# Adding routed expert rows into DRAM by accumulating scatters, in place of a gather and a weighted sum on VectorE

## Chip, cores, metric

One core of one Trainium2 chip. The metric is the device time in microseconds of one execution; the lower, the better.

## The reference

A vision tower of depth one on 32 images: 36 patches and a class token each, so 37 tokens by 32 images, width D = 192. Patches are normed and embedded; an attention-like block of two long convolutions with softmax gates is added; then a mixture of experts with a residual. The last step is the one that the change touches:

```python
scores = jnp.sqrt(jax.nn.softplus(flat @ gate_w))
_, indices = jax.lax.top_k(scores + gate_bias, K)          # K = 2 of E = 8
weights = jnp.take_along_axis(scores, indices, axis=1)
weights = weights / jnp.clip(weights.sum(axis=-1, keepdims=True), 1e-06)
y = _expert(flat, w1s, w2s, w3s)                           # the shared expert
...
return (y + routed).reshape(B, T, D)                       # routed: sum of weight * expert(x)
...
h = h + _L0_ffn_ref(_layernorm(h, axis=-1), ...)
```

`_expert` is `silu(min(x W1, 10)) * clip(x W3, -10, 10) @ W2`, with 768 hidden columns.

## The kernel before

The tokens lie in TILES = 10 tiles of 128 rows (5 per half batch; the fifth of each half has 80 real rows). `h_tok` in SBUF holds the residual, `u_tok` the normed tokens. Up to about 280 us the kernel embeds the patches and does the convolution block; meanwhile the weights of nine experts (shared first) stream through a ring `stage` and are split into a high and a low float16 half by ScalarE (`split_high`) and GpSimd (`split_low`, L378 to L392).

**The shared phase** (s = 0 to 9) runs the shared expert over the ten token tiles. On PE each tile is `up` for two halves of the hidden columns, the transposes of the hidden halves (`turn_h`, L1220), the transposes of the next tile's input (`turn_x`, L1200) and `down`. VectorE does `clip`, `hidden` and `low` (L936, L944, L950), adds the down product to `h_tok` (`add_y`, L960) and copies half of the transposed hidden values (`copy_ha`, L955). Between the tiles VectorE works off the router, piece by piece, by the table `router(s, hh)`: the slots of the tokens (`token_slots`, last line L911, raises `slots_ready`) after (2, 1), the tables of places (`tile_places`, to L921) after (3, 1) and the mixing weights `wk` (`token_weights`, L923 to L932) after (4, 1).

GpSimd goes through `split_low` for all but the last three chunks, puts a number of the row's own place beside each token row (L405), waits for `slots_ready`, and writes the token rows to their slots in the DRAM buffer `x_rows` by ten indirect DMAs (`scatter`, L398), one per tile. It waits for all of them, changes the place column (L412), splits the last three chunks, and sends the ten scatters of the second choice. A token has so two rows in `x_rows`, grouped by expert in ROUTED = 26 tiles of 128; a row carries 512 half-words of the token and one word, the row of `y_rows` that its result belongs to.

**The routed phase** (s = 10 to 35) is software-pipelined in the same way with the weights of the tile's expert, in two written-out pieces and a hardware loop. SyncE waits for all 20 scatters and loads a tile's rows (`load_x`, L319) two tiles ahead. GpSimd per tile: `take_at(i + 2)` (L426) takes the row numbers out of the loaded tile, once its transposes are done, once the store of tile i - 1 has landed; this lets SyncE load the tile after the next. Then `store_y(i)` (L431), an indirect DMA that writes the down product of tile i from `ybuf` to its rows of `y_rows` in DRAM. `ybuf` has two halves, filled by VectorE's `copy_y` (L965).

**The end.** SyncE waits for the last stores, gathers the two rows of each token back to SBUF by ten DMAs (L337); VectorE adds them to `h_tok` with their weights (20 operations, L1030); SyncE writes each finished tile to the output (L343), token-major rows of 768 bytes at eight positions by sixteen images.

Of the kernel before, what the change touches and what calls it, by code (L numbers as in the profile page):

```python
# [12 lines left out]
P = 128  # L13
# [38 lines left out]
XW = ROW // 2 + 1  # L52
# [23 lines left out]
def build(nc, xtok, pos, ident, steps, w_in, g1, b1, rows, cls, wlin_m, wlin_t, chan_m, chan_t,  # L76
          hp_m, hp_t, wout_m, wout_t, gate_m, gate_t, gate_b, tables, upper, w1, w3, w2, out):
    with ExitStack() as ctx:
# [15 lines left out]
        def cut(tensor, dt=F32):  # L94
# [23 lines left out]
        y_at = sb("y_at", [P, 4, 1], I32)  # L118
        g1_sb = sb("g1_sb", [P, FC])
# [65 lines left out]
        gathered = slots[:, 0:TILES * TOPK * D].rearrange("p (t k n) -> p t k n", t=TILES, k=TOPK)  # L185
# [34 lines left out]
        y_rows = nc.dram_tensor("y_rows", [(TOPK * TILES + ROUTED) * P, D], F32).ap()  # L220
# [3 lines left out]
         habs_ready, hsum_ready, xf_turned, xf_copied, shift_ps, shift_set, wc_ready, first_added,  # L224
# [6 lines left out]
         lo_done, h_turned, ha_copied, hb_copied, down_done, y_copied, summed, id16_set, diag_ready,  # L231
         v_base, conv_ready, s_turned, h0_ready, wl_hi, wl_lo, u_hi, u_lo) = (sem(name) for name in """
            s_small s_front s_out ones_set dve_c act_c pool_c wg_ready win_exp hw_ready habs_ready
            hsum_ready xf_turned xf_copied shift_ps shift_set wc_ready first_added cols_ready
# [6 lines left out]
            ha_copied hb_copied down_done y_copied summed id16_set diag_ready v_base conv_ready  # L241
# [5 lines left out]
        s_gather = [sem(f"s_gather{t}") for t in range(TILES)]  # L247
# [48 lines left out]
        def _(sp):  # L296
# [38 lines left out]
            for t in range(TILES):  # L335
                n = min(LT, L - (t % TH) * LT) * BH
                sp.dma_start(gathered[0:n, t, :, :],  # L337
                             y_rows[0:TOPK * TILES * P, :].rearrange("(k t p) n -> p t k n", k=TOPK, t=TILES)[0:n, t, :, :]).then_inc(s_gather[t], 16)
# [9 lines left out]
        def _(pool):  # L348
# [12 lines left out]
            pool.tensor_copy(blank[:, :, XW - 1], tab[:, T_PAD:T_PAD + ROUTED]).then_inc(blank_set, 1)  # L361
# [43 lines left out]
            link(pool.tensor_copy(xr_words[:, :, XW - 1], tab[:, T_ID:T_ID + TILES]))  # L405
# [6 lines left out]
            link(pool.tensor_scalar(xr_words[:, :, XW - 1], xr_words[:, :, XW - 1], float(TILES * P), None, ALU.add))  # L412
# [6 lines left out]
            def take_at(i):  # L419
# [216 lines left out]
        def _(dve):  # L636
# [286 lines left out]
            def token_weights():  # L923
# [7 lines left out]
                for k in range(TOPK):  # L931
                    link(dve.tensor_tensor(wk[:, k, :], wk[:, k, :], gr[:, 3, :], ALU.mult))  # L932
# [40 lines left out]
            def router(s, hh):  # L973
# [15 lines left out]
                elif (s, hh) == (4, 1):  # L989
# [11 lines left out]
            def tiles(s0, n, stored=None):  # L1001

                for i in range(n):
# [5 lines left out]
                    else:  # L1009
                        copy_y(s - 1, 1 - par, 16 * ((i - 1) // 2 + (0 if stored is None else stored)))  # L1010
# [6 lines left out]
            copy_y(NT - 1, 1, 16 * (ROUTED // 2 - 1))  # L1017

            for t in range(TILES + 1):

                for k in range(TOPK):
                    a = t - k
                    if not 0 <= a < TILES:
                        continue
# [351 lines left out]
```

## Time and profile before

| | us |
|---|---|
| median of 3 runs | 555.66 (555.57 to 557.04) |
| the profiled execution | 554.35 |
| its span in the trace | 552.5 |
| PE busy | 399.2 (72%) |
| VectorE (DVE) busy | 377.8 (68%) |
| ScalarE (ACT) busy | 229.6 (42%) |
| GpSimd (POOL) busy | 171.9 (31%) |
| DMA, mean over the span | 74 GB/s, 41.03 MB |

Times inside the kernel are counted from the start of the span. The profiled execution lies 1.85 us above its span, which is what lies around it. Busy times say little here, since the kernel has stages with different limits; the rows that matter are those of a few places, and of the chain of work that ended last. DVE is VectorE, ACT ScalarE, POOL GpSimd, SP SyncE, and PEld the weight load of PE. A landing time is that from the issue of a DMA to its completion.

### The profile page before, as it was taken

The page shows a single profiled execution, that of the slowest core. Times are in us where ns is not written, and L with a number is a line of the kernel's source. Part 1 is how long each engine was busy: PE and PEld are TensorE (multiplying, and loading weights), DVE is VectorE, ACT ScalarE, POOL GpSimd, SP SyncE. Part 2 cuts the span into 40 slices and gives each one's busy share as a digit, 9 for nine tenths or more (in the row PEclk, how much of TensorE's full clock was granted, in tenths as well). Part 3 has the DMA queues.
Part 4 walks back from the last instruction along what each step waited for, and adds up shares of the span by engine and source line. Part 5 has one row for each costly group of instructions (what it writes and reads, how often), then busy time and mean ns, then how long its engine had stood idle before and what let it go on. Part 6 is the DMA issues. An engine that isn't in the chain of part 4 may idle for free.

```text
span 552.5 us, 8519 instructions
## 1 busy us (share of the span) xinstructions
PE 399.2 (72%) x2694; PEld 281.3 (51%) x2695; DVE 377.8 (68%) x725; ACT 229.6 (42%) x430; POOL 171.9 (31%) x136
## 2 busy tenths in 40 slices
PE   2991389985494695039473659799999999899950
PEld 2991223333383484015451536577776777677640
DVE  3938825406999999982648787876666666666644
ACT  1346424435542344000543437354554555455520
POOL 4050202100099989200004457850111211121120
PEclk9997555555598699555676888999999999999995
DMA  8570290200002666400003333020111111111006
GB/s 257 189 187 1 60 246 20 65 16 1 1 1 86 190 194 196 118 1 0 1 0 100 114 86 104 30 80 30 42 45 35 42 36 40 37 34 40 24 23 198
DMA packets 29996, 41.03 MB, mean 74 GB/s; under 512 B 4187, under 2 KB 22443, under 8 KB 29963
## 3 DMA queue, kind: packets, MB, share of 16 engines
q1 hardware_dynamic: 27754, 35.60, 22.3%
q0 software_dynamic: 2208, 4.99, 2.6%
q8 instruction: 20, 0.33, 0.3%
q14 instruction: 14, 0.11, 0.1%
HBM read 31.26 MB, written 9.32 MB: 73 GB/s over the span
## 4 chain that ended last, share of the span: by engine, by line
PE 32%; DVE 9%; POOL 6%; issue 5%; ACT 2%; DMA 2%; SPq 0%; DVEq 0%; POOLq 0%
PE ps L1036 27%; PE ps L1220 4%; POOL x_rows L398 3%; PE ps L1200 1%; DVE run L892 1%; POOL slots L392 1%; DVE h_tok L1030 1%; DMA slots<-y_rows 1%; DVE gs L909 1%; POOL slots L391 1%; DVE gs L880 1%; DVE u_tok L825 1%; DVE front L944 1%; ACT front L587 0%; DMA y_rows<-front,y_at 0%
## 5 line engine op out<-in xcount | busy, mean ns | idle before, releaser
L1036 PE MATMUL ps<-slots,front 128*128 (+6 forms) x1572 | 243.2, 308 | 16.0 <-DVE slots L813 10.9
L1036 PEld LDWEIGHTS ps<-slots,front 128*128 128x128 f16 (+1 forms) x1572 | 162.0, 113 | 67.2 <-issue 24.2
L391 POOL TENSOR_TENSOR slots<-stage,slots 64x768 f16<-64x768 f32 x18 | 49.4, 2747 | 173.2 <-ACT slots L465 172.3
L950 DVE TENSOR_TENSOR front<-front 128x384 f16<-128x384 f32 x72 | 43.7, 606 | 42.4 <-ACT front L587 42.4
L392 POOL TENSOR_TENSOR slots<-stage,slots 128x768 f16<-128x768 f32 (+1 forms) x27 | 56.7, 2099 | 19.9 <-ACT slots L467 17.9
L581 ACT ACTIVATE front<-ps 128x384 f32<-128x384 f32 x72 | 35.1, 487 | 63.9 <-PE ps L1036 62.4
L1036 PE MATMUL ps<-front,slots 128*128 128x192 f32 (+1 forms) x160 | 39.8, 396 | 28.9 <-DVE slots L813 28.9
L587 ACT ACTIVATE front<-front 128x384 f16<-128x384 f32 x72 | 37.6, 523 | 53.9 <-DVE front L944 52.4
L1220 PE MATMUL ps<-id,front 128*128 128x128 f16 x432 | 36.4, 221 | 25.0 <-DVE front L950 20.8
L936 DVE TENSOR_SCALAR front<-ps 128x384 f32<-128x384 f32 x72 | 39.8, 553 | 19.8 <-PE ps L1036 19.7
L1036 PEld LDWEIGHTS ps<-front,slots 128*128 128x128 f32 (+1 forms) x160 | 29.3, 220 | 37.7 <-issue 37.7
L431 POOL DMA_INDIRECT y_rows<-front,y_at x26 | 25.4, 975 | 73.0 <-DVE front L965 73.0
L944 DVE SCALAR_TENSOR_TENSOR front<-front 128x384 f32<-128x384 f32 x72 | 41.1, 571 | 9.9 <-ACT front L581 4.9
L1036 PE MATMUL ps<-slots 128*128 128x320 f16 (+3 forms) x144 | 44.4, 468 | 4.6 <-DVE slots L743 4.6
L801 DVE SCALAR_TENSOR_TENSOR slots<-slots,hp_m_sb 128x800 f32<-128x800 f32 (+29 forms) x55 | 46.9, 852 | 0.0
L1220 PEld LDWEIGHTS ps<-id,front 128*128 128x128 f16 x432 | 28.1, 98 | 36.3 <-DVE front L950 24.1
L801 DVE SCALAR_TENSOR_TENSOR slots<-slots,hp_t_sb 128x400 f32<-128x400 f32 (+29 forms) x55 | 42.4, 771 | 0.0
L465 ACT ACTIVATE slots<-stage 128x1536 f16<-128x1536 f32 x18 | 26.3, 1475 | 24.0 <-DMA stage<-in_w 24.0
L1036 PEld LDWEIGHTS ps<-slots 128*128 128x128 f16 (+3 forms) x144 | 15.2, 137 | 33.6 <-issue 28.1
L597 ACT ACTIVATE front<-ps 128x768 f16<-128x768 f16 x36 | 29.0, 805 | 2.9 <-PE ps L1220 2.9
L426 POOL CAST y_at<-front 128x1 int32<-128x1 f32 x26 | 5.9, 227 | 65.0 <-PE ps L1200 62.7
L477 ACT ACTIVATE std<-std 128x5 f32<-128x5 f32 x8 | 1.6, 205 | 54.0 <-DVE std L666 54.0
(194 smaller groups left out, 471.4 us busy)
## 6 DMA issues: line engine op xcount, KB each, us to landing
stage<-in_w SPq DMA_DIRECT2D x18, 384.0 KB, 3.4
stage<-in_w SPq DMA_DIRECT2D x36, 192.0 KB, 4.0
stage<-in_w SPq DMA_DIRECT2D x9, 576.0 KB, 4.5
slots<-in_xtok SPq DMA_DIRECT2D x10, 384.0 KB, 4.6
x_rows<-slots SPq DMA_DIRECT2D x1, 3341.0 KB, 16.8
front<-x_rows SPq DMA_DIRECT2D x26, 128.5 KB, 2.1
slots<-y_rows SPq DMA_DIRECT2D x8, 192.0 KB, 4.2
out<-h_tok SPq DMA_DIRECT2D x8, 96.0 KB
```

What stands on the lines that cost most here:

```text
L391: link(pool.tensor_tensor(w[64:P, 2, :], stage[64:P, r, I:2 * I], w[64:P, 2, :], ALU.subtract))
L392: pool.tensor_tensor(w[:, 1, :], stage[:, r, 0:n], w[:, 0, :], ALU.subtract).then_inc(lo_split, 1)
L465: act.activation(w[:, 0:3:2, :], stage[:, r, :].rearrange("p (a n) -> p a n", a=2), ACT.Copy).then_inc(hi_split, 1)
L581: act.activation(sg[:, hh, :], ps[:, hh, 0:HI], ACT.Silu).then_inc(silu_done, 1)
L587: act.activation(hhl[:, hh, 0, :], hid[:, hh, :], ACT.Copy).then_inc(hi_done, 1)
L597: act.activation(hT[:, par, 1, :], psum16(5, 2 * HI), ACT.Copy).then_inc(hb_copied, 1)
L801: ins = dve.scalar_tensor_tensor(out=y[m][:, :, o:REAL], in0=v[m][:, :, 0:REAL - o], scalar=hp[m][:, i, j:j + 1], in1=y[m][:, :, o:REAL], ...
L936: dve.tensor_scalar(uc[:, hh, :], ps[:, 2 + hh, 0:HI], LIMIT, -LIMIT, ALU.min, ALU.max).then_inc(clip_done, 1)
L944: dve.scalar_tensor_tensor(out=hid[:, hh, :], in0=sg[:, hh, :], scalar=SILU_LIMIT, in1=uc[:, hh, :], op0=ALU.min, op1=ALU.mult).then_inc(h ...
L950: dve.tensor_tensor(hhl[:, hh, 1, :], hid[:, hh, :], hhl[:, hh, 0, :], ALU.subtract).then_inc(lo_done, 1)
L1036: return pe.matmul(o, lhsT, rhs, start=first, stop=last, skip_group_check=True)
L1220: last = pe.transpose(psum16(4 + hh, 2 * HI)[:, a * P:(a + 1) * P], hhl[:, hh, :, :].rearrange("p a n -> p (a n)")[:, a * P:(a + 1) * P], ...
```

## The change

The mixing weight now travels with the row. A row of `x_rows` has one word more (`X_WT`), GpSimd fills it from `wk` before each round of scatters, and for that `token_weights` is moved from after (4, 1) to after (3, 0) in the router's table and raises `w_ready`. In the routed phase GpSimd takes the weight out of the loaded tile beside the row numbers, and VectorE multiplies by it as it copies the down product (`tensor_scalar` for `tensor_copy`). The buffer `y_rows` becomes `acc_rows`, with one row per token; padding rows have rows of their own behind. After the shared phase GpSimd writes all of `h_tok` there in one DMA and waits for it. The routed rows are then added by indirect DMAs with `compute_op=ALU.add`, each of which waits until the one before has landed. At the end, ten copies go from `acc_rows` to the output, DRAM to DRAM. The gather, its buffer and the twenty VectorE operations are gone.

```diff
@@ sync @@
-                    sp.wait_ge(at_copied, s0 + i - TILES + 1)
+                    sp.wait_ge(at_copied, 2 * (s0 + i - TILES + 1))
                     load_x(s0 + i + 2, i % 2)
...
             for par in range(2):
                 sp.wait_ge(s_y[par], 8 * ROUTED)
-            for t in range(TILES):
-                n = min(LT, L - (t % TH) * LT) * BH
-                sp.dma_start(gathered[0:n, t, :, :],
-                             y_rows[...][0:n, t, :, :]).then_inc(s_gather[t], 16)
             for hb in range(HB):
                 for j in range(TH):
                     n = min(LT, L - j * LT)
-                    sp.wait_ge(summed, hb * TH + j + 1)
+                    at = (hb * TH + j) * P
                     sp.dma_start(out[hb * BH:(hb + 1) * BH, j * LT:j * LT + n, :].rearrange("b l e -> l b e"),
-                                 h_tok[0:n * BH, hb * TH + j, :]).then_inc(s_out, 16)
+                                 acc_rows[at:at + n * BH, :].rearrange("(l b) e -> l b e", b=BH)).then_inc(s_out, 16)
@@ gpsimd @@
-            link(pool.tensor_copy(xr_words[:, :, XW - 1], tab[:, T_ID:T_ID + TILES]))
+            link(pool.tensor_copy(xr_words[:, :, X_AT], tab[:, T_ID:T_ID + TILES]))
+            pool.wait_ge(w_ready, TOPK)
+            link(pool.tensor_copy(xr_words[:, :, X_WT], wk[:, 0, :]))
             pool.wait_ge(slots_ready, 1)
             pool.wait_ge(rows_cleared, 16)
             for t in range(TILES):
                 scatter(0, t)
             pool.wait_ge(s_scatter, 16 * TILES)
-            link(pool.tensor_scalar(xr_words[:, :, XW - 1], xr_words[:, :, XW - 1], float(TILES * P), None, ALU.add))
+            link(pool.tensor_copy(xr_words[:, :, X_WT], wk[:, 1, :]))
...
                     pool.wait_ge(s_y[(i - 3) % 2], 16 * ((i - 3) // 2 + 1))
-                pool.tensor_copy(y_at[:, i % 4, :], xs_words[:, i % 2, XW - 1:XW]).then_inc(at_copied, 1)
+                pool.tensor_copy(y_wt[:, i % 4, :], xs_words[:, i % 2, X_WT:XW]).then_inc(at_copied, 1)
+                pool.tensor_copy(y_at[:, i % 4, :], xs_words[:, i % 2, X_AT:X_WT]).then_inc(at_copied, 1)
 
             def store_y(i):
                 pool.wait_ge(y_copied, TILES + i + 1)
-                pool.wait_ge(at_copied, i + 1)
-                pool.indirect_dma_start(y_rows, bass.IndirectOffsetOnAxis(y_at[:, i % 4, :], 0), ybuf[:, i % 2, :], None).then_inc(s_y[i % 2], 16)
+                pool.wait_ge(at_copied, 2 * i + 2)
+                if i > 0:
+                    pool.wait_ge(s_y[(i - 1) % 2], 16 * ((i - 1) // 2 + 1))
+                pool.indirect_dma_start(acc_rows, bass.IndirectOffsetOnAxis(y_at[:, i % 4, :], 0), ybuf[:, i % 2, :], None,
+                                        compute_op=ALU.add).then_inc(s_y[i % 2], 16)
 
             take_at(0)
             take_at(1)
+            pool.wait_ge(y_copied, TILES)
+            pool.dma_start(acc_rows[0:TILES * P, :].rearrange("(t p) n -> p t n", p=P), h_tok[:, :, :]).then_inc(acc_begun, 16)
+            pool.wait_ge(acc_begun, 16)
@@ vector @@
                 for k in range(TOPK):
-                    link(dve.tensor_tensor(wk[:, k, :], wk[:, k, :], gr[:, 3, :], ALU.mult))
+                    dve.tensor_tensor(wk[:, k, :], wk[:, k, :], gr[:, 3, :], ALU.mult).then_inc(w_ready, 1)
...
-            def copy_y(s, par, n_stored):
+            def copy_y(s, par, wt, n_stored, n_at):
                 dve.wait_ge(down_done, s + 1)
                 at_least(dve, s_y[par], n_stored)
-                dve.tensor_copy(ybuf[:, par, :], ps[:, 7, 0:D]).then_inc(y_copied, 1)
+                at_least(dve, at_copied, n_at)
+                dve.tensor_scalar(ybuf[:, par, :], ps[:, 7, 0:D], y_wt[:, wt, :], None, ALU.mult).then_inc(y_copied, 1)
...
-                elif (s, hh) == (4, 1):
+                elif (s, hh) == (3, 0):
                     token_weights()
...
-            for t in range(TILES + 1):
...
-                    dve.scalar_tensor_tensor(out=h_tok[0:n, a, :], in0=gathered[0:n, a, k, :], scalar=wk[0:n, k, a:a + 1], in1=h_tok[0:n, a, :],
-                                             op0=ALU.mult, op1=ALU.add).then_inc((first_added, summed)[k], 1)
```

**GpSimd at the first round of scatters.** The names: `front<-tab` fills the column of row numbers, `front<-wk` the weights, and `x_rows<-front` is a scatter. Of the kernel before:

```order
L405 COPY front<-tab 128x10 [waits xlo_ready,lo_split]
L398 DMA x_rows<-front,slot_i 3328x257 [waits rows_cleared,slots_ready,pool_c]
L398 DMA x_rows<-front,slot_i 3328x257 x9
L412 TENSOR_SCALAR front<-front 128x10 [waits s_scatter]
L391 TENSOR_TENSOR slots<-stage,slots 64x768 [waits hi_split,s_w0,pool_c]
```

Of the changed kernel:

```order
L401 COPY front<-tab 128x10 [waits xlo_ready,lo_split]
L403 COPY front<-wk 128x10 [waits w_ready,pool_c]
L394 DMA x_rows<-front,slot_i 3328x258 [waits rows_cleared,slots_ready,pool_c]
L394 DMA x_rows<-front,slot_i 3328x258 x9
L410 COPY front<-wk 128x10 [waits s_scatter]
```

All twenty scatters, and what stands between them, are now behind a wait for `w_ready`.

**VectorE between the slots and the weights.** `slot_i<-slot_f` is the end of `token_slots`, `clip` is L936 before and L942 now, `hidden` L944 and L950, `low` L950 and L956. Of the kernel before:

```order
L911 CAST slot_i<-slot_f 128x20 [waits dve_c]
L936 TENSOR_SCALAR front<-ps 128x384 [waits up_done]
L944 SCALAR_TENSOR_TENSOR front<-front 128x384 [waits lo_done,clip_done,silu_done]
L950 TENSOR_TENSOR front<-front 128x384 [waits hi_done]
L936 TENSOR_SCALAR front<-ps 128x384 [waits up_done]
```

Of the changed kernel:

```order
L956 TENSOR_TENSOR front<-front 128x384 [waits hi_done]
L932 TENSOR_TENSOR gs<-gs 128x80
L933 TENSOR_REDUCE wk<-gs 128x10 [waits dve_c]
L932 TENSOR_TENSOR gs<-gs 128x80 [waits dve_c]
L933 TENSOR_REDUCE wk<-gs 128x10 [waits dve_c]
L934 TENSOR_TENSOR gr<-wk 128x10 [waits dve_c]
L935 TENSOR_SCALAR gr<-gr 128x10 [waits dve_c]
L936 RECIPROCAL gr<-gr 128x10 [waits dve_c]
L938 TENSOR_TENSOR wk<-wk,gr 128x10 [waits dve_c]
L938 TENSOR_TENSOR wk<-wk,gr 128x10
L942 TENSOR_SCALAR front<-ps 128x384 [waits up_done]
```

The nine operations on the weights stand between the first `low` behind the slots and the `clip` that followed it; before, they came after the second half of tile 4.

## Rows read from the trace of the kernel before

**Rows 1.** The page: chain that ended last, shares of the span

```profile
PE 32%; DVE 9%; POOL 6%; issue 5%; ACT 2%; DMA 2%; SPq 0%; DVEq 0%; POOLq 0%
```

**Rows 2.** Timeline of POOL: start us, length us, what, idle before and releaser

```profile
328.36 0.20 POOL L405 COPY front<-tab 128x10 f32<-128x10 f32 x1
329.79 1.22 POOL L398 DMA_INDIRECT x_rows<-front,slot_i  x1 [1.23 <-issue]
...
354.53 1.07 POOL L398 DMA_INDIRECT x_rows<-front,slot_i  x1 [0.28 <-POOL slots L392]
...
366.44 0.90 POOL L398 DMA_INDIRECT x_rows<-front,slot_i  x1 [0.30 <-issue]
```

**Rows 3.** The chain in order of time, at the start of the routed phase

```profile
366.44 2.31 DMA x_rows<-front,slot_i
368.76 2.00 DMA front<-x_rows
370.81 0.40 PE ps L1200 x4
```

**Rows 4.** Timeline of PE around two idle stretches and at 370 us

```profile
331.19 0.57 PE L1220 MATMUL ps<-id,front 128*128 128x128 f16 x6 [5.00 <-DVE front L950]
331.55 3.40 PE L1036 MATMUL ps<-slots,front 128*128 128x384 f16 x10
...
335.17 1.79 PE L1036 MATMUL ps<-slots,front 128*128 128x384 f16 x10
...
346.32 0.51 PE L1220 MATMUL ps<-id,front 128*128 128x128 f16 x6 [2.02 <-DVE front L950]
...
370.81 0.40 PE L1200 MATMUL ps<-id,front 128*128 128x128 f16 x4 [0.43 <-DMA front<-x_rows]
```

**Rows 5.** Timeline of DVE: end of the slots, the tile after, the weights

```profile
328.70 0.18 DVE L911 CAST slot_i<-slot_f 128x20 int32<-128x20 f32 x1
...
331.05 0.55 DVE L936 TENSOR_SCALAR front<-ps 128x384 f32<-128x384 f32 x1
...
340.59 0.23 DVE L926 TENSOR_TENSOR gs<-gs 128x80 f32<-128x80 f32 x1
...
342.33 0.37 DVE L932 TENSOR_TENSOR wk<-wk,gr 128x10 f32<-128x10 f32 x2
```

**Rows 6.** By stage: length, PE, PEld, DVE, ACT, POOL busy, PE's clock, DMA share, GB/s

```profile
326.20:331.20 5.00, 0.01 (x1) 0.01 (x1) 4.21 (x8) 1.18 (x3) 3.52 (x3) 1.00 0.79 211
331.60:334.90 3.30, 3.30 (x14) 1.57 (x12) 2.55 (x8) 2.62 (x3) 2.59 (x3) 0.50 0.52 177
345.00:347.90 2.90, 1.58 (x14) 1.13 (x15) 2.81 (x3) 0.37 (x1) 2.74 (x3) 1.00 0.00 0
376.20:519.50 143.30, 135.87 (x1273) 101.75 (x1271) 94.12 (x189) 75.65 (x142) 26.60 (x46) 1.00 0.13 37
```

**Rows 7.** Timeline of POOL in the routed phase

```profile
376.97 0.19 POOL L426 CAST y_at<-front 128x1 int32<-128x1 f32 x1 [5.00 <-PE ps L1200]
...
464.49 0.98 POOL L431 DMA_INDIRECT y_rows<-front,y_at  x1 [2.77 <-DVE front L965]
467.83 0.18 POOL L426 CAST y_at<-front 128x1 int32<-128x1 f32 x1 [2.36 <-DMA y_rows<-front,y_at]
470.55 0.98 POOL L431 DMA_INDIRECT y_rows<-front,y_at  x1 [2.53 <-DVE front L965]
```

**Rows 8.** DMA issues: tiles, engine, operation, count, KB each, us to landing

```profile
front<-x_rows SPq DMA_DIRECT2D x26, 128.5 KB, 2.1
y_rows<-front,y_at POOLq DMA_INDIRECT x26, 2.3
```

**Rows 9.** Timeline at the end: DVE, POOL and the queue of SP

```profile
532.23 0.95 POOL L431 DMA_INDIRECT y_rows<-front,y_at  x1 [4.74 <-DVE front L965]
...
535.08 0.36 DVE L965 COPY front<-ps 128x192 f32<-128x192 f32 x1 [2.66 <-PE ps L1036]
535.71 0.95 POOL L431 DMA_INDIRECT y_rows<-front,y_at  x1 [2.53 <-DVE front L965]
538.09 4.96 SPq L337 DMA_DIRECT2D slots<-y_rows  x10
```

**Rows 10.** The issues of the output on SP: ns min/median/max, first and last start

```profile
L343 SPq DMA_DIRECT2D out<-h_tok x10: 591/617/819, 543.1 to 549.5; - x10
```

**Rows 11.** By stage at the end, columns as in rows 6

```profile
539.90:545.00 5.10, 0.00 (x0) 0.00 (x0) 2.98 (x9) 0.00 (x0) 0.00 (x0) 0.50 0.96 269
547.00:551.00 4.00, 0.00 (x0) 0.00 (x0) 1.87 (x6) 0.00 (x0) 0.00 (x0) 0.50 0.51 162
```

More of the change, by code:

```diff
@@ L51 @@
 ROW = 4 * P
-XW = ROW // 2 + 1
+X_AT, X_WT = ROW // 2, ROW // 2 + 1
+XW = ROW // 2 + 2
 SLOT = 6 * I + 2 * IC * D
@@ L118, in build @@
         y_at = sb("y_at", [P, 4, 1], I32)
+        y_wt = sb("y_wt", [P, 4, 1])
         g1_sb = sb("g1_sb", [P, FC])
@@ L184, in build @@
         assert ROUTED * XW <= SLOT
-        gathered = slots[:, 0:TILES * TOPK * D].rearrange("p (t k n) -> p t k n", t=TILES, k=TOPK)
         front = sb("front", [P, 8832])
@@ L219, in build @@
         x_rows = nc.dram_tensor("x_rows", [ROUTED * P, XW], F32).ap()
-        y_rows = nc.dram_tensor("y_rows", [(TOPK * TILES + ROUTED) * P, D], F32).ap()
+        acc_rows = nc.dram_tensor("acc_rows", [(TILES + ROUTED) * P, D], F32).ap()
         (s_small, s_front, s_out, ones_set, dve_c, act_c, pool_c, wg_ready, win_exp, hw_ready,
-         habs_ready, hsum_ready, xf_turned, xf_copied, shift_ps, shift_set, wc_ready, first_added,
+         habs_ready, hsum_ready, xf_turned, xf_copied, shift_ps, shift_set, wc_ready,
          cols_ready, emb_ready, emb_read, var_ready, std_ready, utok_ready, uT_ready, u_ready, z_ready,
@@ L230, in build @@
          hi_split, lo_split, x_turned, x_copied, up_done, silu_done, clip_done, h_ready, hi_done,
-         lo_done, h_turned, ha_copied, hb_copied, down_done, y_copied, summed, id16_set, diag_ready,
+         lo_done, h_turned, ha_copied, hb_copied, down_done, y_copied, acc_begun, w_ready, id16_set, diag_ready,
          v_base, conv_ready, s_turned, h0_ready, wl_hi, wl_lo, u_hi, u_lo) = (sem(name) for name in """
             s_small s_front s_out ones_set dve_c act_c pool_c wg_ready win_exp hw_ready habs_ready
-            hsum_ready xf_turned xf_copied shift_ps shift_set wc_ready first_added cols_ready
+            hsum_ready xf_turned xf_copied shift_ps shift_set wc_ready cols_ready
             emb_ready emb_read var_ready std_ready utok_ready uT_ready u_ready z_ready z_copied
@@ L240, in build @@
             lo_split x_turned x_copied up_done silu_done clip_done h_ready hi_done lo_done h_turned
-            ha_copied hb_copied down_done y_copied summed id16_set diag_ready v_base conv_ready
+            ha_copied hb_copied down_done y_copied acc_begun w_ready id16_set diag_ready v_base conv_ready
             s_turned h0_ready wl_hi wl_lo u_hi u_lo""".split())
@@ L246, in build @@
         s_y = [sem(f"s_y{j}") for j in range(2)]
-        s_gather = [sem(f"s_gather{t}") for t in range(TILES)]
         block = ctx.enter_context(nc.Block())
@@ L360, in _ @@
             pool.wait_ge(blank_set, 1)
-            pool.tensor_copy(blank[:, :, XW - 1], tab[:, T_PAD:T_PAD + ROUTED]).then_inc(blank_set, 1)
+            pool.tensor_scalar(blank[:, :, X_AT], tab[:, T_PAD:T_PAD + ROUTED], float(TILES * P), None, ALU.subtract).then_inc(blank_set, 1)
             pool.wait_ge(blank_set, 2)
@@ L1009, in tiles @@
                     else:
-                        copy_y(s - 1, 1 - par, 16 * ((i - 1) // 2 + (0 if stored is None else stored)))
+                        copy_y(s - 1, 1 - par, (i - 1) % 4, 16 * ((i - 1) // 2 + (0 if stored is None else stored)),
+                               2 * i + (0 if stored is None else 4 * stored))
                     copy_ha(s, par)
@@ L1016, in _ @@
             tiles(NT - 2, 2, stored=(ROUTED - 2) // 2)
-            copy_y(NT - 1, 1, 16 * (ROUTED // 2 - 1))
-            for t in range(TILES + 1):
[L1021 to L1024, printed above, removed]
-                    if k == 0:
-                        dve.wait_ge(s_gather[a], 16)
-                    else:
-                        dve.wait_ge(first_added, a + 1)
-                    n = min(LT, L - (a % TH) * LT) * BH
-                    dve.scalar_tensor_tensor(out=h_tok[0:n, a, :], in0=gathered[0:n, a, k, :], scalar=wk[0:n, k, a:a + 1], in1=h_tok[0:n, a, :],
-                                             op0=ALU.mult, op1=ALU.add).then_inc((first_added, summed)[k], 1)
+            copy_y(NT - 1, 1, (ROUTED - 1) % 4, 16 * (ROUTED // 2 - 1), 2 * ROUTED)
         @block.tensor
```

1 line of the change is left out of this document (removed).

## Prediction, made before the changed kernel was run

> **What bounds the kernel now.** I read the page's chain of work first, then the timelines of the engines at the two places where that chain leaves PE, then the table by stages.
>
> By shares, PE holds 32% of the chain and GpSimd 6% [rows 1]. GpSimd is busy for a third of the span, and yet a stage is its own: the routed phase cannot start before twenty scatters have landed. The first scatter starts at 329.79, 0.91 us after the slots are ready at 328.88 (328.70 + 0.18) [rows 2, 5]; the second round starts at 354.53 and its last scatter at 366.44 [rows 2]. It lands 2.31 us later, the rows of the first routed tile are loaded in 2.00 us, and PE, which needs them for its transposes, has waited 0.43 us [rows 3, 4]. So GpSimd's chain and the shared phase on PE end together at 370.4 to 370.8. So there is no slack: what makes GpSimd start later than 329.79 comes out at 370.8 in full.
>
> From 376.2 to 519.5 PE is busy for 135.87 of 143.30 us at full clock [rows 6]: 24 tiles, 5.97 us each. VectorE is busy for 94.12 and GpSimd for 26.60 of it; both have room, if nothing makes them wait for long.
>
> The end is a row of steps with nothing beside them. The last down product is copied at 535.08, its store starts at 535.71, and SyncE's gathers start at 538.09, when it has landed [rows 9]. The DMA engines are then 0.96 busy [rows 11], the sums and the output follow, and the span ends at 552.5: 14.4 us after the last store has landed.
>
> **The scatters start later.** Now all of them wait for `w_ready`. VectorE raises it after `token_weights`, which stands where `clip` started at 331.05 [rows 5]. Its nine operations took from 340.59 to 342.70 (342.33 + 0.37), 2.11 us; so the weights are ready at 331.05 + 2.11 = 333.16. GpSimd answers (at most 0.27, as for the last store, at 535.71 after a copy that ended at 535.44 [rows 9]), copies the column (0.20, as L405 [rows 2]), and starts the scatter after the 0.28 to 0.91 us that stood ahead of the first scatters of the two rounds [rows 2, 5]. That is 333.9 to 334.5; since 0.27 and 0.28 both hold the start of a DMA, I count 0.1 less and take 334.1, 4.3 us later than before. Behind it everything on GpSimd is in a row (scatters, three splits, scatters), the one operation at L412 is replaced by one of its size, and SyncE's load waits for the last landing. **+4.3** (4.0 to 4.6). The 2.11 us leave VectorE's work after (4, 1), so the shared phase on PE ends where it did; PE now stops at 370.4 and has its rows at 370.76 + 4.3 = 375.1.
>
> **The clock.** PE then stands still for 4.7 us. Earlier it stood still for 5.00 us up to 331.19; after that the granted clock was 0.50 (the lower level, 1.2 GHz) for 3.3 us, and ten matmuls took 3.40 us, which take 1.79 at 1.00 (2.4 GHz) [rows 4, 6]. After 2.02 us of rest, at 346.32, the clock stayed at 1.00 [rows 4, 6]. 4.7 is near the first of these. The release came with a VectorE operation in both, and here it comes with a load, which PE can't tell. I take one such group of slow matmuls, 3.40 - 1.79 = **+1.6**; its bounds are 0 and 1.9 (the 3.3 us, with six transposes among them).
>
> **The opening write.** After `take_at(1)`, at 376.97 + 0.19 [rows 7], here some 6 us later, GpSimd issues one DMA of 983 KB (1280 rows) and waits for it. No row shows how long GpSimd needs for it. Bounds: 0.98 us as for a store of 128 rows [rows 7], or ten times that. The data takes 983 KB at 162 to 269 GB/s [rows 11], 3.7 to 6.1 us, and a landing 2. At most 18 us. Who waits? `take_at(2)`, which releases the load of tile 14, and the first store. VectorE needs the first store landed only when it copies the third product, about 19 us after the write begins (three tiles of 5.97 and the rest of one). So **0**; hidden by two tiles of PE's work, and at the upper bound a few us would show.
>
> **The routed phase.** A tile's store now waits for the one before to land. Before, `take_at` already waited for just that, one place earlier in the queue: at 467.83 it started 3.34 us after the store at 464.49, released by the landing, and the next store at 470.55 was still released by VectorE [rows 7]. So the wait is new only for the last two stores. GpSimd's second small copy costs 0.2 us of its idle time. VectorE's multiply has the size of its copy (0.36 us [rows 9]), and with one register instruction more for the extra wait it stays within the 49 us in which VectorE is idle there. Stores queue up only if landing, two small copies and a start (L + 0.9, L being the landing time) are over 5.97, from **L = 5.1 us** on. **0**.
>
> **How long does an adding scatter take to land?** No row has one. Below: the 2.3 us of the plain store [rows 8], since the addition may be done in passing. Above: the same with a whole load behind it, 2.3 + 2.1 = 4.4 [rows 8], since the row must be fetched from DRAM first. The fetch may run beside the read of the source and pays the fixed part of a DMA only once, so I take the middle, **L = 3.3**. The Trainium skill (DMA: Bandwidth & Descriptors, Rules for kernel authors) says that an accumulating DMA reads its destination and writes it later; no row here can show it, and taken as two full trips one behind the other it would give the upper bound and the rival below.
>
> **The end.** All times here as in the trace before; the delays above are added last. The second-last store starts at 532.23 and lands at 535.5, in time for the last one, ready at 535.71 plus 0.05 for the operand of the multiply. That one lands at 535.8 + 3.3 = 539.1. Ten copies follow. Their issue takes 0.62 us each [rows 10], and the last one before started at 549.5, 3.0 us ahead of the end [rows 10]: 0.1 + 9 x 0.63 + 3.0 = 8.7. Counted by data: 909 KB at the 162 GB/s of the output alone [rows 11] take 5.6 us, and with the 2.1 us of a small load's landing around them [rows 8] and 0.1 it is 7.8. Both hold; I take 8.7, and 0.3 for reading DRAM in place of SBUF. End at 539.1 + 9.0 = 548.1, against 552.5: **-4.4** (bounds: L = 2.3 and 7.8 give -6.6; L = 4.4, where the last store must wait for the one before, and a source at half the rate give about +2).
>
> The output moves at a DMA share of 0.51, half of the sixteen engines, at 162 GB/s, while the gather had 0.96 and 269 GB/s [rows 11]. Its outer dimension is eight positions, in both kernels. The Trainium skill (DMA: Bandwidth & Descriptors, Anatomy of one DMA) gives 2.0 us plus the bytes at 436 GB/s for a transfer; by that the copies would be an estimated 4.1 us and the end 4.9 us earlier. The trace disagrees: the rate here is 162.
>
> **Sum** against the profiled execution: 554.35 + 4.3 + 1.6 - 4.4 = 555.9. It stands 1.3 us below the median of the runs, so the median becomes 555.66 + 1.5 = **557.2**. A difference of 0.3%, 1.7 us, is about the least that a measurement of this kernel can tell from none.
>
> **Rivals.**
> 1. *The clock does not fall* (the rest of 4.7 us is too short, as that of 2.02 us was). For it: 4.7 is below 5.00. Against: it is far nearer to it. The sum is then -0.1: 555.6. Chance 0.17, no change.
> 2. *The adding scatter is two trips, and the last two stand in a row.* L = 4.4: the second-last lands at 536.6, the last starts at 536.9 and lands at 541.3, and the end is at 550.3 to 551.3 with slower copies from DRAM; the sum is 4.3 + 1.6 - 2.2 = +3.7, up to +4.7: 559.4 to 560.4. It decides from L = 3.5, where a store lands after its follower is ready (535.76 - 532.23). For: the destination must be read. Against: reads can overlap. Chance 0.20, slower.
> 3. *The stores become the bound of the routed phase.* From L = 5.1 every us more costs 26. With L = 6 it is 26 x 0.9 = 23 us, less the slack of two tiles: about 570. For: nothing but that the operation has no row. Against: L would be over twice the plain 2.3. Chance 0.06, slower.
> 4. *The end is much shorter:* the copies, no longer tied to SBUF partitions and free of the gather's traffic, use all engines, 909 KB at 269 GB/s in 3.4 us, and with L = 2.3 the end is at 538.1 + 6.5 = 544.6, -7.9: the sum is -2.0, 553.7. For: the gather had that rate. The fit of the Trainium skill above points the same way. Against: the output pattern keeps its outer eight, and ten issues of 0.62 us take 6.2 alone. Chance 0.08, faster.
>
> My own case has the remaining 0.49, with a range of its own from 555 to 559: its two parts lie on both sides of the 1.7 us, 0.27 no change and 0.22 slower.
>
> **Numbers.** Faster: rival 4 and a little of 1, 0.10. No change: 0.27 and 0.15 of rival 1, 0.42. Slower: 0.22, 0.20 and 0.06, 0.48. The range leaves out rivals 3 and 4 and goes down to my sum with the clock kept and L = 2.3 (4.3 - 5.4 = -1.1, 554.6) with 0.3 us for the bounds of the first term, 554.3, and up to the bounds of rival 2 with a scatter round that starts at its latest, 561.0.
>
> **What would show it.** In the profile of the changed kernel: the first scatter at about 334.1 instead of 329.79, and released by the column `front<-wk`; PE idle for about 4.7 us ahead of the transposes of the first routed tile, with the row loads as its releaser, and a clock of 0.50 behind it; the stretch between that and the last down product as long as before but for that clock; a landing time of 3 to 3.5 us for the adding scatters, none of which has its follower waiting; 8.5 to 9.5 us from the last landing to the end at a DMA share of 0.5. I am wrong if the scatters start before 333, if the landing is above 5, or if the copies out of DRAM move at another rate than 160 GB/s.

## The result, and the profile after

| | before | after |
|---|---|---|
| median, us | 555.98 (4 runs, 555.57 to 557.04) | 561.17 (4 runs, 560.30 to 563.26) |
| the profiled execution | 554.35 | 563.26 |
| its span | 552.5 | 561.4 |

The change makes the kernel slower by 5.2 us, a ratio of 1.0096 (95% interval 1.0064 to 1.0128). The forecast was 557.2 with a range of 554.3 to 561.0: the measured median lies 0.2 us above it.

The two profiled executions differ by 8.9 us, more than the medians, and part of that is not the change's. The profiled execution of the changed kernel is the longest of its four; that of the kernel before is shorter than all four in the table. VectorE is 3.3 us late already in the second layer norm at 60 us, and the slots are ready 2.94 us later (331.82 against 328.88), ahead of anything that the change touches. I therefore count from the slots in each trace, and take totals from medians.

GpSimd from the last copy ahead of the scatters to the last scatter, timeline of the changed kernel (start us, length us, what, idle before and its releaser), as in [rows 2]:

```profile
331.30 0.20 POOL L401 COPY front<-tab 128x10 f32<-128x10 f32 x1
336.12 0.20 POOL L403 COPY front<-wk 128x10 f32<-128x10 f32 x1 [4.62 <-DVE wk L938]
337.05 1.18 POOL L394 DMA_INDIRECT x_rows<-front,slot_i  x1 [0.73 <-POOL front L403]
...
362.24 1.02 POOL L394 DMA_INDIRECT x_rows<-front,slot_i  x1 [0.28 <-POOL slots L388]
...
374.16 0.90 POOL L394 DMA_INDIRECT x_rows<-front,slot_i  x1 [0.30 <-issue]
```

GpSimd rests for 4.62 us with the weights on VectorE as the releaser. The first scatter is 5.23 us behind the slots, where it was 0.91. The first round and the splits then take 25.19 us to the start of the second, where they took 24.74.

PE at the same place, timeline of the changed kernel, as in [rows 4]:

```profile
370.67 1.79 PE L1031 MATMUL ps<-slots,front 128*128 128x384 f16 x10
378.55 0.61 PE L1195 MATMUL ps<-id,front 128*128 128x128 f16 x4 [6.09 <-DMA front<-x_rows]
378.95 3.09 PE L1031 MATMUL ps<-slots,front 128*128 128x192 f16 x18
381.83 0.85 PE L1215 MATMUL ps<-id,front 128*128 128x128 f16 x6
382.47 2.42 PE L1031 MATMUL ps<-slots,front 128*128 x10
```

And the stretch behind the rest as one stage (length, PE, PEld, DVE, ACT, POOL busy, PE's clock, DMA share, GB/s):

```profile
378.60:384.00 5.40, 5.40 (x34) 4.50 (x35) 1.47 (x3) 1.01 (x2) 0.32 (x2) 0.52 0.09 24
```

PE rests for 6.09 us in place of 0.43, and runs the next three groups at the lower clock: 3.09, 0.85 and 2.42 us for groups that take 1.65, 0.50 and 1.79 at the full one, 2.4 us lost.

GpSimd in the routed phase and at the end, timeline of the changed kernel, as in [rows 7] and [rows 9]; the first line is the opening write:

```profile
390.11 1.04 POOL L440 DMA_DIRECT2D acc_rows<-h_tok  x1 [2.59 <-DVE h_tok L966]
...
462.98 1.57 POOL L433 DMA_INDIRECT acc_rows<-front,y_at  x1 [2.17 <-DVE front L972]
466.55 0.18 POOL L424 COPY y_wt<-front 128x1 f32<-128x1 f32 x1 [2.00 <-DMA acc_rows<-front,y_at]
466.68 0.18 POOL L425 CAST y_at<-front 128x1 int32<-128x1 f32 x1
469.06 1.57 POOL L433 DMA_INDIRECT acc_rows<-front,y_at  x1 [2.20 <-DVE front L972]
...
542.92 1.55 POOL L433 DMA_INDIRECT acc_rows<-front,y_at  x1 [4.15 <-DVE front L972]
547.62 1.54 POOL L433 DMA_INDIRECT acc_rows<-front,y_at  x1 [3.15 <-DVE front L972]
```

The last down product of PE, its scaled copy on DVE and the output on SP's queue, same timeline:

```profile
543.94 2.96 PE L1031 MATMUL ps<-slots,front 128*128 x18 [1.05 <-ACT front L603]
546.93 0.42 DVE L972 TENSOR_SCALAR front<-ps,y_wt 128x192 f32<-128x192 f32 x1 [3.82 <-PE ps L1031]
551.22 7.29 SPq L339 DMA_DIRECT2D out<-acc_rows  x10
```

The instructions of the adding store and of the output copies (ns min/median/max, first and last start), and the landing time of the store, as in [rows 8, 10]:

```profile
L433 POOL DMA_INDIRECT acc_rows<-front,y_at x26: 1542/1567/1652, 396.1 to 547.6; - x26
L339 SPq DMA_DIRECT2D out<-acc_rows x10: 635/660/805, 551.2 to 557.8; - x10
DMA to landing us min/median/max: 3.4/3.5/4.6
```

An adding store holds GpSimd for 1.57 us where a plain one took 0.98, and lands after 3.5 us where that took 2.3. GpSimd often waits for the landing in `take_at`, but each store in these rows is still released by VectorE. The opening write held GpSimd for 1.04 us and landed after 5.2. The last down product came under the lower clock as well (2.96 us for 18 matmuls, at a granted clock of 0.54; 1.74 at 1.00 before). From the start of the last store to the end of the span it is 13.8 us, where it was 16.8.

So, counted in the two traces, the 8.9 us are: 2.9 that lie ahead of the slots, 4.3 by which the scatters start later behind them, 0.5 more in the scatters and what stands between them, 2.4 of slow clock behind the rest, about 0.6 in the routed phase and 1.2 at the last down product, less 3.0 saved from the last store's start to the end.

### The profile page after: what moved, and what is told of

Same layout as the page of the kernel before. It is cut to its first block and busy times, and to the rows that moved or that the text cites. A ratio compares the mean times of both kernels' runs of the same rounds, so it can differ in the third digit from the quotient of the medians.

```text
span 561.4 us, 8549 instructions
## 1 busy us (share of the span) xinstructions
PE 408.4 (73%) x2694; PEld 287.6 (51%) x2695; DVE 373.6 (67%) x705; ACT 229.7 (41%) x430; POOL 197.3 (35%) x164
## 5 line engine op out<-in xcount | busy, mean ns | idle before, releaser
L1031 PE MATMUL ps<-slots,front 128*128 (+6 forms) x1572 | 249.7, 314 | 16.3 <-DVE slots L819 11.5
L1031 PEld LDWEIGHTS ps<-slots,front 128*128 128x128 f16 (+1 forms) x1572 | 165.9, 115 | 69.6 <-issue 28.0
L956 DVE TENSOR_TENSOR front<-front 128x384 f16<-128x384 f32 x72 | 43.2, 600 | 48.1 <-ACT front L593 48.1
L433 POOL DMA_INDIRECT acc_rows<-front,y_at x26 | 40.8, 1571 | 49.6 <-DVE front L972 49.2
L942 DVE TENSOR_SCALAR front<-ps 128x384 f32<-128x384 f32 x72 | 39.8, 552 | 19.8 <-PE ps L1031 19.6
L950 DVE SCALAR_TENSOR_TENSOR front<-front 128x384 f32<-128x384 f32 x72 | 41.1, 571 | 9.9 <-ACT front L587 4.8
L424 POOL COPY y_wt<-front 128x1 f32<-128x1 f32 x26 | 8.5, 328 | 66.2 <-DMA acc_rows<-front,y_at 45.4
L1085 PE MATMUL ps<-id_sb,u_tok 128*128 128x128 f32 x20 | 8.6, 429 | 22.0 <-DVE u_tok L743 17.9
```

The lines of the kernel that those rows point to most:

```text
L433: pool.indirect_dma_start(acc_rows, bass.IndirectOffsetOnAxis(y_at[:, i % 4, :], 0), ybuf[:, i % 2, :], None, compute_op=ALU.add).then_inc ...
L942: dve.tensor_scalar(uc[:, hh, :], ps[:, 2 + hh, 0:HI], LIMIT, -LIMIT, ALU.min, ALU.max).then_inc(clip_done, 1)
L950: dve.scalar_tensor_tensor(out=hid[:, hh, :], in0=sg[:, hh, :], scalar=SILU_LIMIT, in1=uc[:, hh, :], op0=ALU.min, op1=ALU.mult).then_inc(h ...
L956: dve.tensor_tensor(hhl[:, hh, 1, :], hid[:, hh, :], hhl[:, hh, 0, :], ALU.subtract).then_inc(lo_done, 1)
L1031: return pe.matmul(o, lhsT, rhs, start=first, stop=last, skip_group_check=True)
```

## The experiments

Each difference below is between medians, against the runs of the kernel before on the same chip, unless it names another.

**The wait alone.** The kernel before, with nothing of the change but the moved weights and the wait for them.

```diff
+            pool.wait_ge(w_ready, TOPK)
             link(pool.tensor_copy(xr_words[:, :, XW - 1], tab[:, T_ID:T_ID + TILES]))
...
-                elif (s, hh) == (4, 1):
+                elif (s, hh) == (3, 0):
                     token_weights()
```

> The kernel before with one thing of the change: the weights move to after (3, 0) and GpSimd waits for them ahead of the first scatter. Theory (the cost of the change is the late start of the scatters and the slow clock behind PE's rest): first scatter 4.3 us later, 2 to 3 us more from PE at the lower clock, so 6 to 7.5 us above the kernel before. Rival (the cost lies in the routed phase, in adding stores that wait for one another): at most 1.5 us above before.

Measured 563.56 against 555.88, ratio 1.0141 (1.0116 to 1.0165): **+7.7 us**, just above the 6 to 7.5 expected. PE's timeline:

```profile
377.96 0.61 PE L1201 MATMUL ps<-id,front 128*128 128x128 f16 x4 [6.11 <-DMA front<-x_rows]
378.36 3.09 PE L1037 MATMUL ps<-slots,front 128*128 128x192 f16 x18
381.24 0.85 PE L1221 MATMUL ps<-id,front 128*128 128x128 f16 x6
381.88 2.41 PE L1037 MATMUL ps<-slots,front 128*128 x10
```

It reproduces PE's rest and the slow groups of the changed kernel without any of its stores. The wait costs more than the whole change does; what else the change does must be a gain.

**The wait, with PE kept at work.** As above, and 48 (in a second kernel 96) transposes into the free bank 6 ahead of PE's wait for the first routed rows; the second kernel has `range(24)`.

```diff
                 else:
+                    at_least(pe, x_copied, s + 1)
+                    for r in range(12):
+                        for a in range(4):
+                            pe.transpose(psum16(6, ROW)[:, a * P:(a + 1) * P], xr[:, s, a * P:(a + 1) * P], id16[:, :])
                     turn_loaded(s + 1, 0, 16)
```

> As the wait alone, and PE does 48 transposes of 128 columns into a free bank ahead of its wait for the first routed rows, 2.6 us at full clock in a rest of some 5 us, so that no rest is longer than about 2.5 us. Theory: the granted clock stays at 1.00 there and the run is 2 to 3 us below the wait alone. Rival (the rest costs only itself, the clock is noise): equal to the wait alone within 0.7 us, or slower by the transposes.

> The wait alone with 96 transposes in PE's rest (5.5 us at full clock of some 6 us; 48 left 3.4 us of rest, and the clock still fell). Theory: the clock stays at 1.00 behind them, and the run is 2.2 to 3 us below the wait alone, about 561, which leaves the bare delay of some 5 us above the kernel before. Rival (48 already took what there was to take): as with 48, 561.9, or slower.

With 48: 561.92, +6.0 over the kernel before, 1.6 less than the wait alone. My expectation was half wrong: a rest of 3.36 us remained, and the clock still fell (the first two groups behind it took 3.08 and 0.71 us, the third 1.79 again). With 96: 560.16, ratio 1.0075 (1.0054 to 1.0097), **+4.2**, 3.5 less than the wait alone, more than the 2.2 to 3 expected. PE's timeline with 96:

```profile
370.07 5.52 PE L1272 MATMUL ps<-id,front 128*128 128x128 f16 x96
376.43 0.40 PE L1201 MATMUL ps<-id,front 128*128 128x128 f16 x4 [0.84 <-DMA front<-x_rows]
376.67 1.65 PE L1037 MATMUL ps<-slots,front 128*128 128x192 f16 x18
378.15 0.50 PE L1221 MATMUL ps<-id,front 128*128 128x128 f16 x6
378.49 1.79 PE L1037 MATMUL ps<-slots,front 128*128 x10
```

The three groups are back at 1.65, 0.50 and 1.79 us. So the wait is two costs: some 4.2 us of delay, and 3.5 in the medians that PE's work in its rest gives back. Of the 3.5 the traces tie 2.4 to the slow groups behind the rest. The remainder is not settled: in the wait alone the last down product took 2.44 us, here 1.84, and in the trace of the wait alone the slots were ready 2.0 us later (331.21 against 329.25), ahead of anything that the two kernels do differently. Both differ from execution to execution.

**The change without the wait.** The changed kernel, the weights at (4, 1), and a column of the tables in their place in both rounds of scatters: this kernel leaves out the mixing weights and scales each routed row by 0 or 1.

```diff
-            pool.wait_ge(w_ready, TOPK)
-            link(pool.tensor_copy(xr_words[:, :, X_WT], wk[:, 0, :]))
+            link(pool.tensor_copy(xr_words[:, :, X_WT], tab[:, T_REAL:T_REAL + TILES]))
...
-            link(pool.tensor_copy(xr_words[:, :, X_WT], wk[:, 1, :]))
+            link(pool.tensor_copy(xr_words[:, :, X_WT], tab[:, T_REAL:T_REAL + TILES]))
...
-                elif (s, hh) == (3, 0):
+                elif (s, hh) == (4, 1):
                     token_weights()
```

> The changed kernel with a column of the tables in place of the weights (the routed rows are scaled by 0 or 1, not by their weights), the weights back at (4, 1), no wait for them. Theory: all that is left is the shorter end, so 2 to 4 us below the kernel before, 7 to 8 below the changed one. Rival (adding stores cost in the routed phase): at or above the kernel before.

Measured 554.05, ratio 0.9970 (0.9955 to 0.9985): **-1.8 us**, just short of the 2 to 4 expected, and clearly not above the kernel before. The end, timeline:

```profile
533.08 1.55 POOL L432 DMA_INDIRECT acc_rows<-front,y_at  x1 [4.15 <-DVE front L971]
537.42 1.54 POOL L432 DMA_INDIRECT acc_rows<-front,y_at  x1 [2.79 <-DMA acc_rows<-front,y_at]
540.97 7.30 SPq L339 DMA_DIRECT2D out<-acc_rows  x10
```

With the clock at its full level the last product is ready at 536.29, but its store starts at 537.42, released by the landing of the store before: 4.34 us from start to start, of which the landing is about 3.5 and the way from there to the next start the rest. By the plain kernel's 0.27 us from copy to store it would have started at 536.56: 0.9 us lost. The other three kernels with adding stores whose last down product took 1.74 us show the same, 4.27 to 4.37 us from start to start with the landing as the releaser. Where that product was slow, as in the profiled changed kernel, it hides this wait. From the start of the last down product to the end it is 17.2 us here, where it was 19.2: 2.0 saved.

**Plain stores.** The changed kernel without `compute_op=ALU.add`; this kernel leaves out the additions, and each row keeps what was written there last.

> The changed kernel with plain scatters in place of adding ones (each row of the output keeps what was written there last, the additions are left out). Theory (adding costs only its landing, at the end): landing 2.3 us in place of 3.5, so 1 to 2 us below the changed kernel, and the routed phase as long as before. Rival (the adding stores hold the routed phase): more than 3 us below it.

Measured 558.54, ratio to the kernel before 1.0054 (1.0032 to 1.0076), 2.6 below the changed kernel. Stores land in 2.3 us again, the last starts 3.48 us after its forerunner, released by VectorE, and the end is 12.6 us from its start. The expectation of 1 to 2 was low. The landing (1.2) and the wait for the forerunner (up to 0.9) make up to 2.1 of it. The last down product ran at full clock here (1.74 us) and not in the profiled changed kernel, and the slow groups behind the rest cost less here; whether that makes up the remainder of the medians is not shown.

The adding stores cost nothing in the routed phase. From its first transposes to the last down product it takes 164.8 us here, and 164.7 in the next kernel, which has adding stores and a rest as long ahead of it.

That pair shows one thing more. PE's timeline here:

```profile
377.42 0.61 PE L1194 MATMUL ps<-id,front 128*128 128x128 f16 x4 [6.04 <-DMA front<-x_rows]
377.82 3.09 PE L1030 MATMUL ps<-slots,front 128*128 128x192 f16 x18
380.70 0.82 PE L1214 MATMUL ps<-id,front 128*128 128x128 f16 x6
381.35 1.81 PE L1030 MATMUL ps<-slots,front 128*128 x10
```

And in the next kernel, two copies for the output:

```profile
376.68 0.61 PE L1193 MATMUL ps<-id,front 128*128 128x128 f16 x4 [6.12 <-DMA front<-x_rows]
377.08 3.09 PE L1029 MATMUL ps<-slots,front 128*128 128x192 f16 x18
379.96 0.69 PE L1213 MATMUL ps<-id,front 128*128 128x128 f16 x6
380.49 1.79 PE L1029 MATMUL ps<-slots,front 128*128 x10
```

The third group is at full speed again in both: 1.8 and 1.6 us lost behind rests of 6.04 and 6.12, where the changed kernel lost 2.4 behind 6.09 and the wait alone 2.4 behind 6.11.

**Two copies for the output.** The changed kernel, images outermost, one DMA per half batch.

```diff
-            for hb in range(HB):
-                for j in range(TH):
...
+            for hb in range(HB):
+                at = hb * TH * P
+                sp.dma_start(out[hb * BH:(hb + 1) * BH, :, :],
+                             acc_rows[at:at + L * BH, :].rearrange("(l b) e -> b l e", b=BH)).then_inc(s_out, 16)
```

> The changed kernel with the output in two copies of 592 rows, the sixteen images as the outer dimension, in place of ten with eight positions outermost. Theory (ten issues of 0.66 us and half the DMA engines hold the end): DMA share near 1 for about 3 us, 7 us from the last landing to the end in place of 10.2, so about 3 us below the changed kernel. Rival (DRAM to DRAM has its own rate, whatever the engines): within 1 us of it.

Measured 556.39, ratio to the kernel before 1.0012 (0.9995 to 1.0028), which is the kernel before within the noise, and **4.8 below the changed kernel** (3 expected; 4.4 of it are in the trace: 5.8 us from the first issue to the end, in place of 10.2).

**The weights on GpSimd.** In the changed kernel, as in the one before, GpSimd rests for 8.85 us ahead of one of its last splits before the scatters, waiting for ScalarE (timeline of the changed kernel):

```profile
325.44 1.64 POOL L387 TENSOR_TENSOR slots<-stage,slots 64x768 f16<-64x768 f32 x1 [8.85 <-ACT slots L471]
```

There it now works out the weights itself (its own `token_weights`, which waits for `chosen_ready`), from the chosen experts: products, three halving adds for each sum of eight, `max`, a power of -1, two products.

```diff
+                if c == NX * CHUNKS - 5:
+                    token_weights()
                 split_low(c)
...
-            pool.wait_ge(w_ready, TOPK)
...
-                elif (s, hh) == (3, 0):
-                    token_weights()
```

> The changed kernel with the mixing weights worked out by GpSimd in its rest ahead of its last splits but two, in place of by VectorE behind the slots. Theory: the first scatter is back within 1 us of where it was, PE's rest is under 1.5 us and its clock stays, so 553.5 to 555.5, 6 to 7.5 below the changed kernel and 1 to 2 below the one before. Rival (GpSimd has no such rest to give, or slows VectorE there): at most 4 us below the changed kernel.

Measured 554.32, ratio 0.9972 (0.9958 to 0.9986): **-1.7 us**, 6.9 below the changed kernel. GpSimd's timeline, with VectorE's last operation on the slots ahead of it:

```profile
329.10 0.18 DVE L935 CAST slot_i<-slot_f 128x20 int32<-128x20 f32 x1
```

```profile
322.90 1.64 POOL L387 TENSOR_TENSOR slots<-stage,slots 64x768 f16<-64x768 f32 x1 [2.03 <-ACT slots L489]
...
330.20 1.29 POOL L394 DMA_INDIRECT x_rows<-front,slot_i  x1 [0.98 <-POOL front L421]
```

The weights took GpSimd 6.8 us and still left it 2.03 us of rest; the first scatter is 0.92 us behind the slots, as before the change. PE's timeline:

```profile
371.65 0.40 PE L1211 MATMUL ps<-id,front 128*128 128x128 f16 x4 [2.05 <-DMA front<-x_rows]
371.88 1.65 PE L1047 MATMUL ps<-slots,front 128*128 128x192 f16 x18
```

Its rest is 2.05 us, above the 1.5 expected, and the clock stays (1.65 us for the 18 matmuls). This is the cure of the wait: it gives what leaving the weights out gave (-1.8).

**Both, and what holds the end.** Both cures in one kernel, twice; then the same with ten copies, images outermost; then with the base of the sums written tile by tile by SyncE.

> Weights on GpSimd and the output in two copies together. If the two are independent, the sum of their gains: 549 to 551, some 5.5 us below the kernel before. Rival (the two copies gained by chance of the clock at the end): 553 or more.

> The version with both cures again, as the base for the two that follow on the same chip: 549 to 551, with the output copied in two DMAs on all engines.

> Both cures, but the output again in ten copies, one per tile, with the images outermost (16 by 8 rows), so that all 16 engines take part. It tells the number of issues (10 x 0.73 us on SyncE) from the number of engines. If the issues bound the end: as with ten copies of eight positions, some 4 us above the two copies. If the engines did: within 1 us of the two copies.

> Both cures, and the base of the sums (residual plus shared expert) is written tile by tile by SyncE as the tiles get ready, in place of by GpSimd in one DMA of 983 KB in the second routed tile. Theory: the 0.65 us for which PE waits behind its own sequencer while that DMA runs is instruction fetch held up by it, and goes: 0.5 to 0.8 us below both cures. Rival: the pause is the loop's or the tile's own: no difference, and a pause of 0.65 us stays there.

Both cures: 549.71, ratio 0.9885 (0.9862 to 0.9908), and again 549.98, ratio 0.9896 (0.9879 to 0.9913). **5.4 to 6.3 us below the kernel before** and more than 11 below the changed one, which is the two gains added. The end, SP's queue and then the stage of the copies (columns as above):

```profile
543.70 1.33 SPq L337 DMA_DIRECT2D out<-acc_rows  x2
```

```profile
545.00:548.50 3.50, 0.00 (x0) 0.00 (x0) 0.00 (x0) 0.00 (x0) 0.00 (x0) 0.50 0.85 257
```

Two issues take 1.33 us in place of 7.29, and the data moves at 257 GB/s with the DMA engines 0.85 busy. The stage of the copies in the changed kernel, for comparison:

```profile
553.00:559.00 6.00, 0.00 (x0) 0.00 (x0) 0.00 (x0) 0.00 (x0) 0.00 (x0) 0.50 0.42 118
```

Ten copies, images outermost: 552.87, ratio 0.9952 (0.9938 to 0.9966), 2.9 above two copies on the same chip, between the two cases of the expectation. SP's queue:

```profile
542.90 6.44 SPq L339 DMA_DIRECT2D out<-acc_rows  x10
```

The number of copies is the larger part of the end: from the first issue to the end it is 5.8 us with two and 8.6 with ten, the images outermost in both. With eight positions outermost ten copies take 10.2 to 10.4, 1.6 to 1.8 more. That part is not only the DMA engines' (share 0.54 from 544.5 to 549.5 us with the images outermost, 0.42 above): the issues also follow one another every 0.64 us in place of 0.73.

The base written early: 549.54, ratio 0.9891 (0.9872 to 0.9911), 0.4 below where 0.5 to 0.8 was expected, and less than these runs can tell apart. In every kernel with the one DMA of 983 KB, PE pauses once for 0.65 to 0.73 us behind its own sequencer in the routed tile in which that DMA runs. The kernel before has no such pause. PE's timeline in the changed kernel:

```profile
394.90 0.49 PE L1215 MATMUL ps<-id,front 128*128 128x128 f16 x6 [0.71 <-issue]
```

With the early base 0.44 us of the pause stay, and the routed phase is no shorter (163.3 us against 162.9 and 163.1). What the pause comes from remains open.

## Why the prediction was off

Two steps of the prediction failed: the end, by the most, and the clock, whose size it took from one case.

**The scatters start later: right.** Forecast +4.3 from the slots; 5.23 - 0.91 = 4.3 in the trace, released by the weights as named, and +4.2 in the medians with PE kept at work. The whole of it came out at PE, as the missing slack said. Two small things were missed in the step. The first round with the splits took 0.5 us more. And "so the shared phase on PE ends where it did" was wrong: PE reached its wait 40.6 us behind the slots, where it was 41.5. The weights had left their place after (4, 1), and the traces put it down to that: with them back there, in the kernel without the wait, it is 41.4, and with them on GpSimd, the splits standing where they stood, 40.3 to 41.0 in five traces. PE's rest so became 6.1 us, not 4.7.

**The end: the largest miss.** "0.1 + 9 x 0.63 + 3.0 = 8.7", and 0.3 for reading DRAM: it was 10.2. The ten issues lie 0.73 us apart, not 0.63, and from the last one to the end it is 3.6, not 3.0. The step took the length of an issue (0.62) for the distance of two; the starts in its own [rows 10], 543.1 and 549.5, are 0.71 apart. The landing was 0.2 longer than forecast. The third part is the last store's wait for its forerunner, 0.9 us where stores add and the last down product runs at full clock. That is rival 2 in small: I had set its threshold at L = 3.5 and left out what GpSimd needs from the landing to the next start, which makes 4.3 us from start to start of a landing of 3.5. Forecast -4.4; from the last down product on it is -2.0 in the trace without the wait, and -1.8 in that kernel's medians. In the profiled changed kernel the saving counted from the last store's start is 3.0: there the slow last down product hid the wait, and cost 1.2 us itself. The mechanism, issues in a row, was right, and ten copies against two showed it. But the copies moved at 118 GB/s, and "at another rate than 160 GB/s" was my own sign of being wrong; why the rate was lower than that of the output before is not settled.

The Trainium skill (DMA: Bandwidth & Descriptors, Anatomy of one DMA) gives the fit of 2.0 us plus the bytes at 436 GB/s, an estimated 4.1 us for 909 KB in one transfer. It is measured there for DMAs that GpSimd issues, a condition that my use of it left out: SyncE issues these. The traces disagree with it as a price for ten copies, 10.2 us; the two copies, 5.8 us, come nearer.

**The clock: right in kind, its size taken from one case.** "I take one such group of slow matmuls, 3.40 - 1.79 = +1.6", with a bound of 1.9. Behind rests of 6.0 to 6.1 us the traces show 1.6, 1.8, 2.4 and 2.4 us lost. So 1.6 is the low end of what was measured, and the bound was too low: the granted clock was 0.50 for 3.3 us in [rows 6] and 0.52 for 5.4 us in the profiled changed kernel. With PE kept at work the kernel won back 3.5 us in the medians, of which 2.4 are these groups in the traces. Rival 1 (the clock stays) did not happen in any run with such a rest, even with 3.36 us of it behind the 48 transposes; behind the rests of 1.8 to 2.1 us of the cured kernels the clock stayed.

**The routed phase: right but for 0.6 us.** The landing of 3.5 us was far below the 5.1 from which stores queue up, and no tile waited for a store. The opening write, 1.04 us on GpSimd and 5.2 to landing, was hidden as a transfer, but PE paused once for 0.7 us in its tile, which I had at nothing. Rival 3 did not happen.

**Landing: 3.5 us** for a forecast of 3.3, between the bounds. The addition's other price, 0.6 us more of GpSimd per store, cost nothing. The Trainium skill (DMA: Bandwidth & Descriptors, Rules for kernel authors) says that an accumulating DMA reads its destination and writes it later. The traces don't show the reading by itself, only a price of 1.2 us, and not that of two full trips (4.4).

**The sum.** By the medians the wait alone cost +7.7, where the prediction had 4.3 + 1.6 = 5.9, and the change without it gave -1.8, where it had -4.4. Together that is 5.9, against 5.2 measured for the whole. So the end, with the pause in the routed phase, was off by 2.6 and the wait by 1.8, both to the same side. Of the 1.8 the traces show 0.5 in the scatters' round and 0 to 0.8 in the clock; the remainder stays open, and the last down product at the lower clock (0.7 us in the trace of the wait alone) may be part of it. Rival 4, the shorter end, did not happen: the ten copies kept their eight positions outermost. The most likely verdict of the three, slower at 0.48, was what came. The centre and the upper end of the range were too low.

## What to carry to other kernels

Before data is sent along with a scatter, look at when it is ready against the scatter's own releaser: one value from a queue that is 4 us behind delays a whole chain, and if PE waits at its end, the lower clock behind the rest comes on top. Price that as a range: rests alike to 0.1 us cost 1.6 to 2.4 here. If the consumer of a small value has a rest early enough, let it work out the value itself. Count a row of equal DMAs at the end of a kernel by the distance from one issue's start to the next, not by an issue's length, and try merging them. Where each store waits for the one before, count from start to start.

## What was not expected of the hardware

- PE was at the lower clock after rests of 6.0 to 6.1 us and of 3.36 us (behind 48 transposes at a granted clock of 1.00), not after 0.84 (behind 96) nor after 1.8 to 2.1. The last down product stands behind a sparse stretch that is alike in all kernels. It took 1.74 us in six of the thirteen profiled executions and 1.84 to 3.06 in the others; with 3.06 the granted clock was 0.50, with 1.74 it was 1.00.
- An indirect DMA of 128 rows of 768 bytes takes GpSimd 0.98 us when it writes and 1.57 when it adds, and lands in 2.3 and 3.5 us. From the start of an adding one to that of the next that waits for it, it is 4.3.
- While GpSimd ran its splits, some of VectorE's operations of 0.56 us took 1.3 to 2.1 us (four between 344 and 355 us in the kernel before).
- A copy from DRAM to DRAM of the same 909 KB took 10.2 us in ten DMAs with eight positions outermost, 8.6 in ten and 5.8 in two with sixteen images outermost, from the first issue to the end.
